# A two-layer cross-attention and expert kernel with its opening stage rearranged

**Profile.** One profiled execution on the slowest core, in us unless ns is written; L12 is line 12 of the kernel. 1 busy time (PEld: TensorE's weight loads), 2 busy tenths in 40 slices (PEclk: granted clock), 3 DMA queues, 4 the chain that ended last, 5 costly groups with the idle time before them and its releaser, 6 DMA issues.

```text
span 287.5 us, 4971 instructions
## 1 busy us (share of the span) xinstructions
PE 262.9 (91%) x1558; PEld 214.1 (74%) x1558; DVE 213.9 (74%) x657; ACT 155.6 (54%) x396; POOL 147.8 (51%) x147
## 2 busy tenths in 40 slices
PE   2549699999999999989999999699989999999995
PEld 1426478988887778777788887367766898998994
DVE  7985676766666666768777877989999988767770
ACT  3115776446563455366677776564545746355541
POOL 0742931768654010567678779364445646333431
PEclk9957999999999999999999999999999999999999
DMA  7935300532165776920000000003442400000000
GB/s 221 341 78 37 71 3 1 148 105 64 52 146 145 181 190 156 365 58 0 1 2 0 3 1 0 0 2 105 125 138 63 117 5 1 13 17 9 11 11 21
DMA packets 38027, 21.64 MB, mean 75 GB/s; under 512 B 12320, under 2 KB 34800, under 8 KB 37872
## 3 DMA queue, kind: packets, MB, share of 16 engines
q1 hardware_dynamic: 36848, 20.06, 26.0%
q10 hardware_dynamic: 1152, 1.25, 1.3%
HBM read 15.21 MB, written 5.77 MB: 73 GB/s over the span
## 4 chain that ended last, share of the span: by engine, by line
PE 81%; issue 6%; DVE 5%; ACT 4%; POOL 2%; POOLq 0%; ACTq 0%; DVEq 0%
PE bank L1343 11%; PE bank L1345 11%; PE bank L1344 11%; PE bank L1563 7%; PE bank L1456 6%; PE bank L1429 6%; PE bank L1626 5%; PE bank L1534 5%; PE bank L1445 3%; PE bank L1549 3%; PE bank L1579 2%; PE bank L1507 2%; PE bank L1400 2%; PE bank L1430 1%; POOL scale L688 1%
## 5 line engine op out<-in xcount | busy, mean ns | idle before, releaser
L1214 DVE SCALAR_TENSOR_TENSOR ub<-th,bank 128x256 f32<-128x256 f32 x64 | 26.1, 414 | 9.7 <-ACT th L917 8.8
L1091 DVE TENSOR_REDUCE mx<-bank 128x6 f32<-128x462 f32 (+1 forms) x48 | 27.6, 578 | 6.8 <-PE bank L1430 5.2
L917 ACT ACTIVATE th<-bank 128x256 f32<-128x256 f32 x64 | 24.0, 381 | 10.4 <-PE bank L1345 9.8
L772 POOL TENSOR_TENSOR inter<-z,comb 128x512 f32<-128x512 f32 x16 | 16.7, 1045 | 25.1 <-DVE comb L1321 15.7
L1343 PE MATMUL bank<-w_hi,lhs_hi 128*128 128x512 f32 x64 | 27.4, 427 | 1.5 <-DVE ub L1214 1.0
L680 POOL TENSOR_TENSOR scale<-var,root 128x1 f32<-128x1 f32 x24 | 13.3, 556 | 29.9 <-DVE var L1105 29.9
L1345 PE MATMUL bank<-w_hi,lhs_lo 128*128 128x512 f32 x64 | 25.2, 395 | 0.0
L1344 PE MATMUL bank<-w_lo,lhs_hi 128*128 128x512 f32 x64 | 25.2, 394 | 0.0
L719 POOL TENSOR_TENSOR kbd<-k_t,hmask_s 128x1232 f32<-128x1232 f32 x8 | 18.1, 2269 | 11.1 <-PE bank L1430 11.1
L1429 PE MATMUL bank<-kbd,q_t 128*128 128x462 f32 (+1 forms) x48 | 22.0, 540 | 0.6 <-issue 0.6
L1534 PE MATMUL bank<-b_all,xn_t 128*128 128x462 f32 (+1 forms) x48 | 18.8, 517 | 3.2 <-DVE p L1243 3.2
(11 more groups left out here) (180 smaller groups left out, 754.0 us busy)
## 6 DMA issues: line engine op xcount, KB each, us to landing
vw<-vw_scratch SPq DMA_DIRECT2D x8, 640.0 KB, 4.5
vw_scratch<-vws SPq DMA_DIRECT2D x8, 320.0 KB, 3.1
w_s<-w1t_in SPq DMA_DIRECT2D x8, 256.0 KB, 3.1
w_last<-w1last_in SPq DMA_DIRECT2D x8, 256.0 KB, 3.8
vw_scratch<-vws SPq DMA_DIRECT2D x4, 256.0 KB, 3.6
wide_s<-gu_in SPq DMA_DIRECT2D x1, 1024.0 KB, 6.0
vw_scratch<-vws SPq DMA_DIRECT2D x4, 192.0 KB, 3.1
down_s<-down_in SPq DMA_DIRECT2D x1, 576.0 KB, 8.6
```

The source lines that it names most:

```text
L917: ac.activation(th[:, e % 4, :], bank[e % 4][:, F0:2 * F0], ACT.Tanh, scale=0.5).then_inc(b_tanh, 1)
L1091: ve.tensor_reduce(mx[:, t % 2, h0:h1], src[:, 0:(h1 - h0) * K].rearrange("p (h k) -> p h k", k=K), AX.X, ALU.max).then_inc(done, 1)
L1214: ve.scalar_tensor_tensor(out=ub[:, e, :], in0=th[:, e % 4, :], scalar=1.0, in1=bank[e % 4][:, 0:F0], op0=ALU.add, op1=ALU.mult).then_inc( ...
```

**Timings so far.**

| | before |
|---|---|
| time, median of 3 runs (lowest to highest) | 289.29 us (288.87 to 289.42) |
| the profiled execution: its time | 289.29 us |
| its span | 287.5 us |
| TensorE (PE) busy | 262.9 us, 91% |
| VectorE (DVE) busy | 213.9 us, 74% |
| ScalarE (ACT) busy | 155.6 us, 54% |
| GpSimd (POOL) busy | 147.8 us, 51% |
| TensorE's share of the chain that ended last | 81% |
| mean granted TensorE clock | 0.982 |

**Reference program.**

```python
def layer0_attention(q_in, ctx, mask):            # 16 heads of 8
    q, k, v = heads(q_in @ Wq + bq), heads(ctx @ Wk + bk), heads(ctx @ Wv + bv)
    s = einsum('bhqd,bhkd->bhqk', q, k) / sqrt(8)
    return merge(softmax(where(mask, -1e15, s)) @ v) @ Wo + bo

def layer0_experts(x):                            # top 2 of 8 experts
    comb = normalized_top2(softmax(x @ Wg.T))
    return sum(comb[..., e] * (glu(x @ W1[e].T + b1[e]) @ Wo.T + bo) for e in range(8))

def layer1_attention(x, ctx):                     # 16 heads of 64
    xn = layernorm(x) * gamma + beta
    q, (k, v) = xn @ w_q, split(ctx @ w_kv)
    return (softmax(q @ k.T / 8) @ v @ w_out + b_out) * tanh(gate)

def layer1_experts(x):                            # top 2 of 16 experts, and a shared one
    return sum(c_e * ((silu(x @ g_e) * (x @ u_e)) @ d_e)) + shared(x)

x = x + layer0_attention(layernorm(x), ctx, mask)
x = x + layer0_experts(layernorm(x))
x = x + layer1_attention(layernorm(x), ctx)
x = x + layer1_experts(layernorm(x))
```

**Patch.** The first transfers are put on other queues in another order: the weights `w0` are cut into the pair that k and v need and the rest, the identity matrix comes apart from its second half, the large input `vpat` is dropped, and no transfer waits for another one. `v_rows` gets a ninth column of ones per head, so the transfers into `vbd` carry the ones, and `vbd` is zeroed half by VectorE and half by GpSimd. Only the padding of `p` is zeroed, and `pair_q` and `pair_o` are gone: a folded product of one head now uses 64 array rows, with twice as many products of half the columns, and each ScalarE copy that feeds them covers all 128 partitions. GpSimd writes `kbd` in three pieces with a signal each, and waits only for the half of k that it reads. TensorE first does 4 products of zeros. The whole table `AT` is replaced by new planned starts, so the order of work on each engine changes all over the kernel; one entry is shown, with the first ScalarE piece of step c (the one that waits for `gu` and `rsh`), and the planned start of those loads.

```diff
...
 AT = {
...
     "act.step_c": (
-        (158.95, 165.04, 173.34, 173.70, 180.88, 183.95, 193.35, 199.53,),
+        (106.18, 106.55, 109.51, 109.87, 110.55, 111.53, 111.90, 112.27,),
...
     "sp.last_loads": (
-        (102.73,),
+        (100.19,),
     ),
...
-            pair_q = sb("pair_q", [128, 8, 2, D], on=weights)
-            pair_o = sb("pair_o", [128, 8, 2, D], on=weights)
+            wq_t = sb("wq_t", [128, 8, D], on=weights)
+            wo_s = sb("wo_s", [128, 8, D], on=weights)
...
-        v_rows = sb("v_rows", [KP, B, D])
+        v_rows = sb("v_rows", [KP, B, H, OW])
...
-        sets = (("ctx", "w0"), ("ident", "cols"), ("x0",), ("x1",), ("wq",), ("wout", "gate", "wv"), ("wk",),
-                ("wg", "wgl"), ("rows",), ("mask",), ("hmask", "bv"), ("vpat",), ("wo0",), ("gu", "rsh"), ("down",))
+        sets = (("ctx", "w0a"), ("eye", "w0b"), ("cols", "hmask"), ("x0",), ("x1",), ("mask", "bv"), ("less", "wq"), ("wk",),
+                ("wout", "gate", "wv"), ("wg", "wgl"), ("rows",), ("wo0",), ("gu", "rsh"), ("down",))
...
+        WARM, VBD_DVE = 4, 4
...
+        def four_heads(products, i):
+
+            i, h = divmod(i, 2)
+            return products[:, :].rearrange("p (c h d) -> p c h d", h=2, d=D)[:, 4 * i:4 * i + 4, h, :]
...
             def loads():
                 yield
-                srcs = {"ctx": (ctx_s[:, :], ctx_t), "w0": (w0_s[:, :, :], w0), "hmask": (hmask_s[:, :], hmask),
-                        "bv": (bv_s[:, :], bv.broadcast_to([KP, D]))}
+                srcs = {"ctx": (ctx_s[:, :], ctx_t), "w0a": (w0_s[:, 0:2, :], w0[:, 0:2, :]), "hmask": (hmask_s[:, :], hmask),
+                        "w0b": (w0_s[:, 2:4, :], w0[:, 2:4, :]), "wq": (wq_s[:, :], wq), "wk": (wk_s[:, :, :], wk),
+                        "x1": (xr[:, 2:B, :], x[:, 2:B, :]), "wout": (wout_s[:, :, :], wout), "wv": (wv_s[:, :, :], wv),
+                        "gate": (gate_s[:, :], gate.broadcast_to([128, 1])),
+                        "rows": (rows_s[:, :, :], rows.unsqueeze(0).broadcast_to([128, 3, D])),
+                        "wg": (wg_s[:, :], wgt_in), "wgl": (wgl_s[:, :], wglast.broadcast_to([128, E0]))}
                 for n, (dst, src) in srcs.items():
                     sp.dma_start(dst, src).then_inc(load[n], 16)
-                loaded(sp, "vpat")
-                srcs = {"wq": (wq_s[:, :], wq), "wk": (wk_s[:, :, :], wk)}
-                for n, (dst, src) in srcs.items():
-                    sp.dma_start(dst, src).then_inc(load[n], 16)
 
             def values():
                 yield
                 sp.wait_ge(v_done, 2)
-                sp.wait_ge(vbd_init, 1)
+                sp.wait_ge(vbd_init, 2)
                 for c in range(PC // 2):
                     for h, key, row, n in segments(c):
-                        src = v_rows[key:key + n, :, :].rearrange("k t (a d) -> k (t a) d", a=2)
-                        sp.dma_start(vbd[row:row + n, :, :, c, h * OW:h * OW + HD].rearrange("p t a d -> p (t a) d"),
-                                     src[:, :, h * HD:(h + 1) * HD]).then_inc(v_diag, 16)
+                        src = v_rows[key:key + n, :, :, :].rearrange("k t (a h) o -> k (t a) h o", a=2)
+                        sp.dma_start(vbd[row:row + n, :, :, c, h * OW:(h + 1) * OW].rearrange("p t a o -> p (t a) o"),
+                                     src[:, :, h, :]).then_inc(v_diag, 16)
 
             def more_loads():
                 yield
-                srcs = {"wout": (wout_s[:, :, :], wout), "wv": (wv_s[:, :, :], wv), "wg": (wg_s[:, :], wgt_in),
-                        "wgl": (wgl_s[:, :], wglast.broadcast_to([128, E0])),
-                        "gate": (gate_s[:, :], gate.broadcast_to([128, 1]))}
-                for n, (dst, src) in srcs.items():
-                    sp.dma_start(dst, src).then_inc(load[n], 16)
+                sp.dma_start(wo0_s[:, :, :], wo0).then_inc(load["wo0"], 16)
...
                 ps.memset(one[0:1, :], 1.0).then_inc(one_done, 1)
+                ps.memset(vbd[:, VBD_DVE:B, :, :, :], 0.0).then_inc(vbd_init, 1)
...
                 if t == 0:
                     loaded(pool, "hmask")
-                    pool.wait_ge(k_done, 2)
+                pool.wait_ge(k_done, t // 4 + 1)
                 wait(pool, a_scores, (t - 1) * 3)
-                ps.tensor_tensor(kbd[:, t % 2, :].rearrange("p (h k) -> p h k", h=H),
-                                 k_t[:, t * KP:t * KP + K].unsqueeze(1).broadcast_to([128, H, K]),
-                                 hmask_s[:, :].unsqueeze(2).broadcast_to([128, H, K]), ALU.mult).then_inc(a_kbd, 1)
+                for h0, h1 in GROUPS:
+                    ps.tensor_tensor(kbd[:, t % 2, h0 * K:h1 * K].rearrange("p (h k) -> p h k", k=K),
+                                     k_t[:, t * KP:t * KP + K].unsqueeze(1).broadcast_to([128, h1 - h0, K]),
+                                     hmask_s[:, h0:h1].unsqueeze(2).broadcast_to([128, h1 - h0, K]),
+                                     ALU.mult).then_inc(a_kbd, 1)
...
-                srcs = {"x0": (xr[:, 0:2, :], x[:, 0:2, :]), "ident": (id_s[:, :, :], ident), "cols": (cols_s[:, :], cols),
-                        "vpat": (vpat_s[:, :], vpat), "mask": (mask_s[:, :, :], mask), "x1": (xr[:, 2:B, :], x[:, 2:B, :]),
-                        "rows": (rows_s[:, :, :], rows.unsqueeze(0).broadcast_to([128, 3, D])),
-                        "wo0": (wo0_s[:, :, :], wo0)}
+                srcs = {"x0": (xr[:, 0:2, :], x[:, 0:2, :]), "cols": (cols_s[:, :], cols), "eye": (id_s[:, 0, :], ident[:, 0, :]),
+                        "mask": (mask_s[:, :, :], mask), "bv": (bv_s[:, :], bv.broadcast_to([KP, D])),
+                        "less": (id_s[:, 1, :], ident[:, 1, :])}
                 for n, (dst, src) in srcs.items():
...
-                act.wait_ge(bd_zero, 2)
-                for h in range(2):
-                    yield
-                    half = slice(64 * h, 64 * h + 64)
-                    ac.activation(pair_o[half, :, h, :], wout_s[half, :, :], ACT.Copy,
-                                  scale=tanh_g[half, 0:1]).then_inc(outw_done, 1)
+                ac.activation(wo_s[:, :, :], wout_s[:, :, :], ACT.Copy, scale=tanh_g[:, 0:1]).then_inc(outw_done, 1)
...
-                    if f == 0:
-                        act.wait_ge(bd_zero, 1)
                     i = f - F_WQ
-                    src = src[:, :].rearrange("p (c d) -> p c d", c=4)
-                    for h in range(2):
-                        half = slice(64 * h, 64 * h + 64)
-                        last = ac.activation(pair_q[half, 4 * i:4 * i + 4, h, :], src[half, :, :], ACT.Copy)
-                    last.then_inc(fill_done[f % 2], 1)
+                    ac.activation(wq_t[:, 4 * i:4 * i + 4, :], src[:, :].rearrange("p (c d) -> p c d", c=4),
+                                  ACT.Copy).then_inc(fill_done[f % 2], 1)
                 elif f < F_B:
                     hi, i = (a_hi, f - F_A) if f < F_M else (m_hi, f - F_M)
-                    ac.activation(hi[:, i * 512:(i + 1) * 512], src[:, :], ACT.Copy).then_inc(hi_done, 1)
+                    ac.activation(four_heads(hi, i), src[:, :].rearrange("p (c d) -> p c d", c=4),
+                                  ACT.Copy).then_inc(hi_done, 1)
                 elif f < F_VW:
...
-                for buf in (pair_q, pair_o):
-                    ve.memset(buf[:, :, :, :], 0.0).then_inc(bd_zero, 1)
-                ve.memset(p[:, :, :, :], 0.0).then_inc(p_zero, 1)
+                ve.memset(pt[:, 0, 0:2, :], 0.0).then_inc(warm_zero, 1)
+                ve.memset(v_rows[:, :, :, :], 1.0).then_inc(v_ones, 1)
+                ve.memset(vbd[:, 0:VBD_DVE, :, :, :], 0.0).then_inc(vbd_init, 1)
+                ve.memset(p[:, :, :, K:KP], 0.0).then_inc(p_zero, 1)
+                link(ve.memset(mark[:, :], BIG))
+                link(ve.memset(lg[:, :], BIG))
                 yield
                 first_stats(0, 0, 2)
-                yield
-                loaded(dve, "vpat")
-                ve.tensor_copy(vbd[:, :, :, :, :].rearrange("p t a c o -> p (t a) (c o)"),
-                               vpat_s[:, :, :].rearrange("p c o -> p (c o)").unsqueeze(1)
-                               .broadcast_to([128, 2 * B, PC // 2 * HH * OW])).then_inc(vbd_init, 1)
                 yield
                 first_normed(0, 0, 2)
                 yield
...
                     yield
                     loaded(dve, "bv")
                     dve.wait_ge(v_ready, i + 1)
-                    ve.tensor_tensor(v_rows[:, 4 * i:4 * i + 4, :],
-                                     bank[4 + i][0:KP, :].rearrange("p (t d) -> p t d", d=D),
-                                     bv_s[:, :].unsqueeze(1).broadcast_to([KP, 4, D]), ALU.add).then_inc(v_done, 1)
-                yield
-                first_stats(1, 2, B)
-                loaded(dve, "cols", "ident")
+                    if i == 0:
+                        dve.wait_ge(v_ones, 1)
```

(186 more changed lines are left out.)

4 lines of the change are left out of this document (1 added, 3 removed), and 314 rows, old and new, of the table AT.

**Predicted.** The kernel was taken as bound by a chain of small dependencies in the first 40 us, then by TensorE. Gains of 2 + 2 + 1.5 + 2 + 1.5 = 9 us gave 280.0 us, range 275.0 to 284.5.

**Outcome.** New time over old: 0.9521, so faster.

| | before | after |
|---|---|---|
| time, median (lowest to highest) | 289.32 us (288.87 to 289.42) | 275.48 us (274.39 to 276.21) |
| ratio to before, 95% interval | 1 | 0.9521 [0.9485, 0.9558] |
| the profiled execution: its span | 287.5 us | 273.3 us |
| PE busy | 262.9 us | 263.7 us, 3.8 us of it products of zeros |
| DVE busy | 213.9 us | 209.1 us |

The kernel became 13.8 us faster; 9.3 us was forecast, and the time lies inside the range, near its fast end.

A forecast was written before the change was run, and what follows sets the result against it.

The forecast's parts named there:

- Earlier statistics: In the opening, the statistics of x move about 2 us forward, since less is zeroed ahead of them on VectorE.
- GpSimd's power without the copy beside it: In the opening chain, taking VectorE's vbd copy out of the way of GpSimd's power of two columns gives 2 us.
- The first normalizations: In the opening chain, two small VectorE normalizations beside GpSimd's kbd products, now in pieces, gain 1 to 2 us.
- Half-sized ScalarE work for the folded products and earlier weights: Later in the opening, half-sized ScalarE work for the folded products and earlier weights remove some 2 us of waits.
- the products themselves: TensorE's folded products stream the same number of columns and should be neutral.
- The clock: In the opening, TensorE stays busier and regains 1 to 2 us of the lost clock.
- The order behind the opening: Later in the kernel, the new order may win or lose a microsecond or two.
- The way to the other side: Among the first experts, ScalarE's first step c piece stalls on late weights, giving 291 us; chance of slower 0.05.

**Why the direction and the main mechanism were right and the size was too small.**

**The main cause.** The kernel is 13.8 us faster because the chain to the first normalized tiles was shortened and the order of work was planned for it, so that TensorE has no long wait in the opening any more and keeps its full clock. The first attention scores started at 11.4 us instead of 19.9 us; TensorE's time without real work in the first 40 us fell by 9.0 us, its busy time for real work by 3.0 us net, and its later idle time by 2.2 us, together the 14.2 us between the spans. I had put the most that the stretch from 10 to 40 us could give at 12.8 us and counted on 9; it gave nearly all of it, 9.0 us of idle time and all 3.1 us of slowness. Putting VectorE's old fills and its copy into `vbd` back cost 8.8 us (with some 0.8 us of extra fills that the old kernel didn't have at that place), going back to the old order of work 6.5 us, and writing `kbd` in whole instructions 4.9 us. These three sum to 20.2 us, more than the whole gain: they are not shares, since each reopens the same kind of wait.

**Earlier statistics (2 us forecast).** Right: they started at 5.64 us instead of 7.71, 2.1 us earlier.

**GpSimd's power without the copy beside it (2 us forecast).** Right in kind and near in size: 0.71 us instead of 3.55, so 2.8 us. With the copy put back beside it the power took 3.55 us again.

**The first normalizations (1 to 2 us forecast).** Too small. The two small VectorE instructions took 1.64 us instead of 4.50, 2.9 us less. The pieces of `kbd` are the reason: with each tile's `kbd` in one instruction again in the new kernel they took 4.61 us. (That instruction also waited for both halves of k, but these were ready 0.18 us before it started.) The three steps so far were forecast at 5.5 us together and gave 7.8; TensorE's first transpositions came 7.7 us earlier. I had read the pieces as an earlier signal to TensorE; they also let VectorE in between. The Trainium skill, page "GPSIMD Engine Reference", section "Specifications", says that GpSimd shares its SBUF interfaces with VectorE, with contention for instructions in a two-port mode or with two SBUF inputs. As to the sharing the trace agrees: 4.61 us beside two long products against 1.64 us beside pieces. Whether the normalization is an instruction of one of these two kinds no run here shows.

**Half-sized ScalarE work for the folded products and earlier weights (2 us forecast).** Wrong for the ScalarE work: with the folded products made from pairs again, and their zeroing hidden in idle time, the kernel took 274.72 us against 275.48, no difference. That the products themselves would be neutral was right: 8.0 us of TensorE either way. The waits themselves did go: between 20 and 40 us TensorE's idle time fell from 2.8 us to nothing. With the old order of work in the new kernel 1.1 us of it came back, so the new order accounts for part of it; the rest stays open, and the new order of the transfers was not tried by itself.

**The clock (1 to 2 us forecast).** Too small. The granted clock was 0.71 and 0.77 in the two stretches from 10 to 30 us and is 1.00 there now, so all 3.1 us of slowness in them was regained; I had seen it and counted half. That the busy time as a whole fell by nearly the same, 3.0 us, is in part chance: 1.5 us of it is the v products (3.50 us before, 2.02 after), most of them in the first 10 us with a granted clock of 1.00 on record, and some later groups got longer. The clock also falls when the old order is put into the new kernel, but it is the smaller part of what that costs: its four executions took 280.73, 281.85, 282.03 and 283.68 us at mean granted clocks of 1.000, 0.988, 0.987 and 0.976, so the one execution with the full clock lost 5.3 us against the changed kernel, and the others 1.1 to 3.0 us more. In the slowest of them TensorE had been busy for 1.11 us of the 3 us ahead of the first fall and 3.90 us of the 5 us ahead of the second. The Trainium skill, page "TensorE: Matmul & The Clock Gate", section "HAM oscillation — how this bites in real kernels", describes a clock that falls again and again where waits come between groups of products. The trace agrees: the granted clock was 0.59 and 0.52 in the stretches behind these two, and 1.00 throughout in the changed kernel, which was busy for 2.29 us and 5.00 us of the same two.

**The order behind the opening (a microsecond or two either way forecast).** This is the step that missed most. In the kernel before the new order alone saved 3.4 us; in the new kernel the old one cost 6.5 us. Before I put it back I had bounded its worth by what TensorE's idle time behind 40 us lost, about 2 us. Part of the gain is the order's own. With the old order TensorE waits 3.2 us for VectorE's `p` ahead of the scores of step c, and 1.0 or 1.1 us between 20 and 40 us for `a_lo`, the low part of a folded product, in the old code and in the new; with the new order the first of these waits is 0.2 us and the second is gone. Another part comes only with the new code, since the old code loses the full clock with either order: in the new code the old order made the clock fall in three of four executions, which puts the median 1.2 us above the execution without a fall. The rest of the 3.1 us between 6.5 and 3.4 is not explained, and at the width of the intervals it may be nothing. That an order planned for late inputs stops fitting once they come 8 us earlier is my reading of it.

**The way to the other side (291 us, by a ScalarE piece that waits for late weights).** It did not come. The weights were issued at 107.05 us, the piece ran at 112.59 us, and ScalarE had no idle time ahead of it. The plan had put the piece 6.0 us behind the issue, and it ran 5.5 us behind; the transfers took 4.8 to 5.1 us, so little was to spare. Small stalls of this kind did come: at 84 and 94 us TensorE waited 1.4 us in all for ScalarE's `vws`, a wait that the kernel before did not have.

**The products of zeros.** I gave them no term, and that was right: without them the kernel took 275.57 us against 275.48. In the first 10 us the granted clock on record was 1.00 with them and without.

**What to carry to other kernels.**

An early wait of the busiest engine costs its own length and mostly the lower clock behind it too, so the value of closing it is read from the idle time and from busy time at a low granted clock together, and when one change closes all such waits, all of that slowness should be counted, not half. Where the clock falls in some executions and not in others, compare their times first: here that separated what the order costs by itself (5.3 us, from one execution) from what the clock adds (1.1 to 3.0 us). When inputs are made to come earlier in a kernel whose order of work is fixed, plan the order anew before judging the change: here the code gave 6.9 us, the order 3.4 us, and both 13.8 us. And a long GpSimd instruction beside short VectorE ones should be cut, even where nobody needs its first part early.

**What the runs showed of the hardware that I had not expected.**

- Two VectorE normalizations of 128x128 took 4.50 and 4.61 us beside two GpSimd products of 2.2 us each, and 1.64 us beside six pieces. In the other direction GpSimd's power of two columns took 3.55 us beside a VectorE copy of 3.15 us, and 0.71 us alone.
- A VectorE copy wrote 5760 f32 elements per partition in 3.15 us (0.55 ns each). Fills were slower: three fills with 6656 elements together, one behind the other, took 5.71 us by their own rows (0.86 ns each), and 6.49 us from the start of the first to the start of what came next (0.98 ns each).
- A short wait can stand ahead of a fall of the clock: TensorE was busy 3.90 us of 5 us, with one wait of 1.03 us, and in the next 5 us the granted clock was 0.52. On the other hand 2.29 us of busy time in the 3 us from 8 to 11 us of the changed kernel was followed by no fall:

```profile
8.00:11.00 3.00, 2.29 (x15) 1.46 (x13) 2.45 (x5) 0.67 (x3) 3.00 (x5) 1.00 1.01 388
```

- In the first microseconds the recorded clock doesn't tell TensorE's speed. The same four products of 128x320 took 781 ns each in the changed kernel and 458 ns each in one execution of the same kernel with the old order of work, and the granted clock on record is 1.00 in both.
